# Large convolution as 64x64 quarters of TensorE's array, added up from two PSUM banks

## The chip, the cores and the metric

The kernel runs on all 8 cores of one Trainium2 chip, and every core does the same work on its own share. The metric is the device time of the slowest core in microseconds. Engines: TensorE (PE, with its weight loads as PEld), VectorE (DVE), ScalarE (ACT), GpSimd (POOL), SyncE (SP, which mostly issues DMAs).

## What is computed

A metaformer block on x of (16, 96, 56, 56): two depthwise convolutions with batch norm, a binarised feed-forward layer, window attention, and a mixture of experts. The change touches the first of these, where a 31x31 and a 5x5 kernel run over every channel:

```python
x = x + _L0_conv_ref(_ln_c(x), w_large, gamma_large, beta_large, w_small, gamma_small, beta_small)
...
def _dw_conv_bn(x, w, gamma, beta):
    C = x.shape[1]; k = w.shape[-1]; p = k // 2
    y = jax.lax.conv_general_dilated(x, w, window_strides=(1, 1), padding=((p, p), (p, p)), feature_group_count=C)
    mean = jnp.mean(y, axis=(0, 2, 3), keepdims=True)
    var = jnp.var(y, axis=(0, 2, 3), keepdims=True)
    return (y - mean) * jax.lax.rsqrt(var + EPS) * g + b
```

## The kernel before

The program has stages that follow one another with barriers between: norm statistics over x (`norm_statistics`), the convolution (`convolve`), and then feed-forward, attention and experts, which the change leaves alone. Every core convolves all 16 images of 96 channels, since the batch norm needs them.

In `convolve` the channels come in turn, c = 0 to 95, two making a pair n. For the large kernel an image is cut into blocks of 8 rows by 16 columns (TR = 8, TC = 16). The 128 pixels of a block lie on the partitions, and the blocks (4 block columns of 7 block rows of 16 images, 448 in all) are the columns of a matmul. A block reaches its neighbours by (a, b): a from -2 to 2 block rows, b from -1 to 1 block columns, 15 shifts. For each there is one 128x128 matrix of taps. The partition of a pixel is 8 times its column in the block plus its row, and the outputs stand in the opposite order of columns. So the two halves of partitions are the two halves of the block's columns, and a matrix for b = 1 or b = -1 has one quarter of 64x64 that is all zeros, since the taps reach only 15 columns. Values are kept as two f16 halves (hi, lo), so each shift is three products (`three_products`, L513 to L516): hi taps with hi x, hi taps with lo x, lo taps with hi x. A channel's 45 matmuls add up in one PSUM bank, `large[:, c % 2]`. The small kernel works alike on whole rows, with 15 matmuls (`small_kernel`, L532).

Order on the engines. Each engine's list is written by `staggered`: at step s the stages run on channel s less their lag (PREPARE 0, MOVE 1, SPREAD 3, CONVOLVE 4, MOMENTS 5, VARIANCE 6, FINISH 7). PE runs `large_kernel(c)` and then `small_kernel(c)` (L558 to L560), and after each pair one product for averages (L566). ScalarE spreads the hi taps into `matrices` (L588), and copies a channel's result from PSUM into y in two pieces of 336 and 112 columns (L609, L610); the second is masked by `in_tile`, since the last block column is half outside the image. VectorE spreads the lo taps (L678), takes `bn_stats` of y (L686) and of the small result (L688), normalises x (L657, L661, L666) and scales the finished rows (L751). SP moves x into tiles (L423), the result into rows (L410), and loads small_taps (L128) and x (L136); ScalarE's queue loads taps (L121).

Semaphores that matter: `large_made` counts large channels that PE has finished; `y_copied` counts pieces copied out, and PE waits for it before it writes a bank again (L523); `stats` lets y be overwritten; `hi_spread` and `lo_spread` let PE start a channel. `matrices` and the banks are double, so all of this has one channel's time.

Of the kernel before, what the change touches and what calls it, by code (L numbers as in the profile page):

```python
# [27 lines left out]
B, C, HW = 16, 96, 56  # L28
ROWS = HW // 2
PITCH = 72  # L30
PIX = PITCH + HW
COLS = B * ROWS
# [5 lines left out]
LARGE_AT = TC * STEP + TR  # L38
RUN = 3 * TC * STEP
LINE = RUN + (TC - 1) * STEP + TR  # L40
STRIDE = 2 * PITCH
SMALL_RUN = 2 * STRIDE + PIX
SMALL_LINE = SMALL_RUN + PIX
# [95 lines left out]
def norm_statistics(nc, x_pix, w_large, w_small, lines, small_lines, pix_mean, pix_rstd, tiles_set, tile_x, ident,  # L139
# [11 lines left out]
    with nc.cleanup_on_exit(), ExitStack() as ctx:  # L151
# [28 lines left out]
        @block.sync  # L180
        def _(sp):
            sp.dma_start(wl[:], w_large).then_inc(w_loaded, 16)
            sp.dma_start(ws[:], w_small).then_inc(w_loaded, 16)
            for n in range(CHUNKS):

                before(sp, summed, n - XRING + 1)
                before(sp, squared, n - XRING + 1)
                if n < XRING:
                    sp.dma_start(x_in[:, n % XRING], x_pix[n]).then_inc(x_loaded[n % XRING], 16)
                else:  # L190
                    for parity in range(2):
                        rows = slice(PITCH * parity, PITCH * parity + HW)
                        sp.dma_start(x_in[rows, n % XRING], x_pix[n, rows]).then_inc(x_loaded[n % XRING], 16)
            load_pair(sp, x_pix, channel_buffers, 0)
            sp.wait_ge(lines_stored, 64)
            load_taps(sp, lines, channel_buffers, 0)
            load_small_taps(sp, small_lines, channel_buffers, 0)
            for n in range(1, PLACES):
                load_pair(sp, x_pix, channel_buffers, n)
            for c in range(1, RING):  # L200
                load_taps(sp, lines, channel_buffers, c)
            for n in range(1, SMALL_RING):
                load_small_taps(sp, small_lines, channel_buffers, n)

        @block.scalar
        def _(act):
# [101 lines left out]
def convolve(nc, x_pix, x_rev, lines, small_lines, bn_scale, bn_shift, x1, ln_total, ln_total_sq, pix_mean, pix_rstd, tiles_set,  # L308
# [4 lines left out]
    with nc.cleanup_on_exit(), ExitStack() as ctx:  # L313
# [33 lines left out]
        lost = sb("p2_lost", [PIX, 4])  # L347
        off = sb("p2_off", [PIX, 4])
        offset = sb("p2_offset", [PIX, PARTS, 2])
        large = ps("p2_large", [PIX, 2, 512])  # L350
        small = ps("p2_small", [PIX, 2, 512])
        means = ps("p2_means", [PIX, 512])
        placed, last_squares_summed = sem("p2_biases_placed"), sem("p2_last_squares_summed")
        params_loaded, average_made, masks_made, tile_mask_made, eps_set, rows_cleared, sums_cleared = (
            sem(f"p2_{n}") for n in ("params", "average_made", "masks_made", "tile_mask_made", "eps_set", "rows_cleared", "sums_cleared"))
# [39 lines left out]

        by_slot = lambda t: t.rearrange("p (s r m) -> p m s r", m=TR // 2, r=RBLOCKS)

        def rows_moved(eng, n, parities):

            eng.wait_ge(y_copied, 4 * n + 4)  # L400
            before(eng, large_done, 2 * (n - ROWS_PAIRS) + 2)
            source, to = y[:, n % Y_PAIRS, :, :], y_rows[:, n % ROWS_PAIRS, :, :, :]
            per, per_to = Y_PAIRS * 2 * COLS, ROWS_PAIRS * TR * SLOT_RUN
            for j in range(CBLOCKS):
                cols = min(TC, HW - TC * j)
                for e in parities:
                    rows = bass.AP(source.tensor, source.offset + (TR * (TC - cols) + e) * per + j * BROW,
                                   [[2 * per, cols * TR // 2], [COLS, 2], [1, SLOT_RUN]])
                    place = PITCH * e + HW - TC * j - cols
                    eng.dma_start(bass.AP(to.tensor, to.offset + place * per_to, [[per_to, cols], [1, TR * SLOT_RUN]]),  # L410
                                  rows).then_inc(y_moved[n % Y_PAIRS], 16)
# [15 lines left out]
        def _(sp):  # L427
# [2 lines left out]

            def move_to_tiles(n):
                tiles_moved(sp, n, (0, 1) if n > 0 else (0,))

            def load_next(n):

# [76 lines left out]
        def _(pe):  # L512
# [5 lines left out]
            def large_kernel(c):  # L518
                n, v = c // 2, c % 2
                pe.wait_ge(hi_spread, c + 1)  # L520
                pe.wait_ge(lo_spread, c + 1)
                pe.wait_ge(x_moved[n % RING], MOVES * 16 * (n // RING + 1))
                before(pe, y_copied, c - 1, 2)  # L523
                out = large[:, c % 2, 0:COLS].rearrange("p (j n) -> p j n", n=BROW)
                hi, lo = (tile_x[:, n % RING, :, v, half, :] for half in range(2))
                for k, (a, b) in enumerate(BLOCK_SHIFTS):
                    cols = lambda s, t: t[:, max(0, s[1]):CBLOCKS + min(0, s[1]), max(0, s[0]) * B:(RBLOCKS + min(0, s[0])) * B]
                    mm = three_products(cols((-a, -b), out), matrices[:, c % 2, 0, a + 2, b + 1, :], matrices[:, c % 2, 1, a + 2, b + 1, :],
                                        cols((a, b), hi), cols((a, b), lo), k == 0, k == len(BLOCK_SHIFTS) - 1)
                mm.then_inc(large_made, 1)  # L530

            def small_kernel(c):  # L532
# [38 lines left out]
        def _(act):  # L571
            def halves(n):
                act.wait_ge(normed, n + 1)
                before(act, conv_done, 2 * (n - RING) + 2)
                act.activation(halves_of_x(n, 0), by_block(norm[:]), ACT.Copy).then_inc(hi_made, 1)  # L575
                if n == 0:
                    high_of(0)
                    tiles_moved(act, 0, (1,))

            def spread_high(c):  # L580
                if c > 0:
                    high_of(c)

            def high_of(c):
# [11 lines left out]
            def copy_large(c):  # L596
# [6 lines left out]
                if n >= Y_PAIRS:  # L603
                    act.wait_ge(stats, (n - Y_PAIRS + 1) * 5)
                    act.wait_ge(y_moved[n % Y_PAIRS], MOVES * 16 * (n // Y_PAIRS))
                end = (CBLOCKS - 1) * BROW
                by_batch = lambda t: t.rearrange("p (j r b) -> p j b r", r=RBLOCKS, b=B)
                by_row = lambda t: t.rearrange("p (j b r) -> p j b r", r=RBLOCKS, b=B)
                act.activation(by_row(y[:, n % Y_PAIRS, v, 0:end]), by_batch(large[:, c % 2, 0:end]), ACT.Copy).then_inc(y_copied, 1)  # L609
                act.activation(y[:, n % Y_PAIRS, v, end:COLS].rearrange("p (b r) -> p b r", b=B),  # L610
                               large[:, c % 2, end:COLS].rearrange("p (r b) -> p b r", b=B),
                               ACT.Identity, scale=in_tile[:, 0:1]).then_inc(y_copied, 1)

            def copy_small(c):
                n, v = c // 2, c % 2
# [36 lines left out]
        def _(dve):  # L652
# [10 lines left out]
            def low_halves(n):  # L663
                before(dve, conv_done, 2 * (n - RING) + 2)
                dve.wait_ge(hi_made, n + 1)
                dve.tensor_tensor(halves_of_x(n, 1), by_block(norm[:]), halves_of_x(n, 0), ALU.subtract).then_inc(lo_made, 1)  # L666
                if n == 0:
                    low_of(0)

            def spread_low(c):  # L670
                if c > 0:
                    low_of(c)

            def low_of(c):
# [2 lines left out]
                before(dve, large_made, c - 1)  # L677
                dve.tensor_copy(spread_to(c, 1), every_shift(c, 1)).then_inc(lo_spread, 1)  # L678

            def moments(c):  # L680
                n, v = c // 2, c % 2
                if c == C - 1:
                    scale_large(PAIRS - 2)
                dve.wait_ge(y_copied, 2 * c + 2)
                before(dve, averaged, n)
                dve.bn_stats(part[:, 12 * v:12 * v + 6], y[:, n % Y_PAIRS, v, :]).then_inc(stats, 1)  # L686
# [1735 lines left out]
```

## Time and profile before

| | |
|---|---|
| median of the runs shown | 1758.63 us (1755.94 to 1761.33, 2 runs) |
| profiled execution, its own time | 1749.74 us |
| its span, slowest core (core 6) | 1747.1 us |
| PE busy | 1548.9 us, 89% |
| PEld busy | 1058.2 us, 61% |
| VectorE, ScalarE, GpSimd busy | 1291.5, 1044.7, 499.6 us |
| large matmuls (L514, L515, L516) | from 124.9 to 876.1 us |

The profile is one execution on the slowest core. Busy time of an engine is the union of its instructions; matmuls are pipelined, so each is recorded longer than the distance to the next one, and the distance between starts is the better measure of what one costs. A line such as L514 can be that of a helper that both kernels use; the names (`p_large`, `p_small`) tell them apart.

### The profile page before, as it was taken

What the parts mean: (1) busy time and instruction counts of PE and PEld (TensorE: products, weight loads), DVE (VectorE), ACT (ScalarE), POOL (GpSimd) and SP (SyncE); (2) the same over time, 40 slices, a digit from 0 to 9 for tenths busy, and PEclk for the clock granted to TensorE, in tenths of its full rate; (3) what the DMA queues carried; (4) which work ended last, traced back from release to release, by engine and by line L of the source; (5) the groups of instructions that cost most, each with busy time, mean ns of one, the idle gap of its engine ahead of it and who ended that gap; (6) DMA issues with size and microseconds to landing.
All of it is one profiled execution on the core that took longest, in us unless ns stands there. A gap on an engine that the chain in (4) does not pass through costs nothing. (4 is left out here: it accounts for less than half of the span.)

```text
span 1747.1 us, 35587 instructions; the slowest of 8 cores (1730.2 to 1747.1 us)
## 1 busy us (share of the span) xinstructions
PE 1548.9 (89%) x13036; PEld 1058.2 (61%) x13036; DVE 1291.5 (74%) x2497; ACT 1044.7 (60%) x1545; POOL 499.6 (29%) x665
## 2 busy tenths in 40 slices
PE   6859999898999999999969799388888885889998
PEld 2327777676777777777745355256666663746665
DVE  6866777576677667677569788778888885758887
ACT  3635555454555555555556499277777774667776
POOL 1000222121222222222278200224444444413333
PEclk8989999999999999999989899778888886579999
DMA  8899999999999999999500000000000000012121
GB/s 247 239 231 226 240 223 233 202 233 211 240 220 239 232 230 235 238 232 230 131 5 1 1 1 1 0 2 2 2 2 2 2 3 1 2 47 70 53 70 42
DMA packets 150126, 210.66 MB, mean 121 GB/s; under 512 B 64132, under 2 KB 112968, under 8 KB 149826
## 3 DMA queue, kind: packets, MB, share of 16 engines
q1 hardware_dynamic: 120972, 113.70, 28.0%
q10 hardware_dynamic: 28982, 94.69, 23.0%
q8 instruction: 105, 1.72, 0.4%
q14 instruction: 67, 0.55, 0.1%
HBM read 178.03 MB, written 3.80 MB: 104 GB/s over the span
## 5 line engine op out<-in xcount | busy, mean ns | idle before, releaser
L514 PE MATMUL p_large<-tile_x,p_matrices 128*128 128x240 f16 (+5 forms) x1440 | 424.6, 295 | 3.4 <-DMA tile_x<-p_pix_x 3.4
L515 PE MATMUL p_large<-tile_x,p_matrices 128*128 128x240 f16 (+5 forms) x1440 | 424.6, 295 | 0.0
L516 PE MATMUL p_large<-tile_x,p_matrices 128*128 128x240 f16 (+5 forms) x1440 | 424.5, 295 | 0.0
L487 POOL TENSOR_TENSOR x<-x,p_small_part 128x336 f32<-128x336 f32 x47 | 43.0, 915 | 569.6 <-ACT p_small_part L642 545.4
L588 ACT ACTIVATE p_matrices<-taps 128x1920 f16<-128x1920 f16 x96 | 172.3, 1795 | 39.4 <-issue 37.4
L514 PEld LDWEIGHTS p_large<-tile_x,p_matrices 128*128 128x128 f16 x1440 | 144.8, 101 | 51.4 <-issue 3.5
L516 PEld LDWEIGHTS p_large<-tile_x,p_matrices 128*128 128x128 f16 x1440 | 140.9, 98 | 48.3
L515 PEld LDWEIGHTS p_large<-tile_x,p_matrices 128*128 128x128 f16 x1440 | 140.9, 98 | 47.8
L1804 POOL TENSOR_TENSOR a_p_lo<-a_p_f,a_p_hi 128x384 f16<-128x384 f32 x128 | 114.2, 913 | 165.7 <-ACT a_p_f L1671 164.9
L686 DVE BATCH_NORM_STATS2 p_part<-p_y 128x6 f32<-128x448 f32 x96 | 60.2, 627 | 125.6 <-PE p_means L566 78.9
L2255 DVE TENSOR_TENSOR m_h_lo<-m_h,m_h_hi 128x1176 f16<-128x1176 f32 x64 | 129.0, 2016 | 32.3 <-ACT m_h_hi L2245 32.3
L514 PE MATMUL p_small<-p_pix_x,small_taps 128*128 128x336 f16 (+2 forms) x480 | 127.0, 280 | 26.9 <-DMA small_taps<-small_lines 14.4
L515 PE MATMUL p_small<-p_pix_x,small_taps 128*128 128x336 f16 (+2 forms) x480 | 134.5, 280 | 0.0
L609 ACT ACTIVATE p_y<-p_large 128x336 f32<-128x336 f32 x96 | 42.5, 443 | 143.2 <-PE p_large L516 142.2
L516 PE MATMUL p_small<-p_pix_x,small_taps 128*128 128x336 f16 (+2 forms) x480 | 119.2, 279 | 0.0
L678 DVE COPY p_matrices<-taps 128x1920 f16<-128x1920 f16 x96 | 109.5, 1141 | 0.0
L2275 POOL TENSOR_TENSOR x<-x,m_y 96x392 f32<-96x392 f32 x64 | 65.7, 1026 | 153.1 <-DVE m_y L2263 153.1
L620 ACT ACTIVATE p_y_small<-p_small,p_in_image 128x448 f32<-128x448 f32 x96 | 60.9, 635 | 71.1 <-PE p_small L516 68.2
L642 ACT ACTIVATE p_small_part<-p_y_small,p_offset,p_gain 128x168 f32<-128x168 f32 x96 | 61.0, 691 | 67.8 <-DVE p_offset L746 67.8
L2241 ACT ACTIVATE m_h<-m_y 128x1176 f32<-128x1176 f32 x64 | 73.7, 1151 | 39.9 <-PE m_y L2216 39.8
L688 DVE BATCH_NORM_STATS2 p_part<-p_y_small 128x6 f32<-128x448 f32 x96 | 59.3, 618 | 44.7 <-ACT p_y_small L620 44.7
L666 DVE TENSOR_TENSOR p_pix_x<-p_norm,p_pix_x 128x896 f16<-128x896 f32 x48 | 52.4, 1092 | 51.7 <-ACT p_pix_x L575 51.7
(355 smaller groups left out, 4122.5 us busy)
## 6 DMA issues: line engine op xcount, KB each, us to landing
taps<-lines ACTq DMA_DIRECT2D x186, 480.0 KB, 8.7
x_c<-in_x_pix SPq DMA_DIRECT2D x48, 448.0 KB, 8.7
small_taps<-small_lines SPq DMA_DIRECT2D x48, 416.0 KB, 7.0
tile_x<-p_pix_x SPq DMA_DIRECT2D x285, 56.0 KB
p_x_in<-in_x_pix SPq DMA_DIRECT2D x40, 392.0 KB
m_gates<-gates SPq DMA_DIRECT2D x16, 588.0 KB, 4.1
x<-in_x_rev SPq DMA_DIRECT2D x12, 672.0 KB, 10.0
p_y_rows<-p_y SPq DMA_DIRECT2D x285, 21.0 KB
```

The source lines that it names most:

```text
L514: pe.matmul(out, t_hi, hi, start=first, stop=False)
L515: pe.matmul(out, t_hi, lo, start=False, stop=False)
L516: return pe.matmul(out, t_lo, hi, start=False, stop=last)
L588: act.activation(spread_to(c, 0), every_shift(c, 0), ACT.Copy).then_inc(hi_spread, 1)
L620: act.activation(y_small[:, n % SMALL_PAIRS, v, :], small[:, c % 2, 0:COLS], ACT.Identity, scale=in_image[:, 0:1]).then_inc(small_copied, 1)
L642: act.activation(by_slot(small_part[:, n % PARTS, v, :]), slots, ACT.Identity, scale=gain[:, n % PARTS, 2 * v + 1:2 * v + 2], bias=offset[ ...
L678: dve.tensor_copy(spread_to(c, 1), every_shift(c, 1)).then_inc(lo_spread, 1)
L686: dve.bn_stats(part[:, 12 * v:12 * v + 6], y[:, n % Y_PAIRS, v, :]).then_inc(stats, 1)
L1804: pool.tensor_tensor(p_lo[:, u, bank].rearrange("p h q -> p (h q)"), p_f[:, u, bank], p_hi[:, u, bank].rearrange("p h q -> p (h q)"), ALU. ...
L2241: act.activation(h[:, u], y1[:, u, :, 0:TILE], ACT.Gelu, scale=1.0 / W_SCALE).then_inc(active[u], 1)
L2255: dve.tensor_tensor(h_lo[:, s % 4], h[:, u], h_hi[:, s % 4], ALU.subtract).then_inc(lo_made[u], 1)
L2275: pool.tensor_tensor(tile_of(T * i + v), tile_of(T * i + v), y[:, u, :], ALU.add).then_inc(added[u], 1)
```

## The change

The large kernel's matrices are used as four quarters of 64 rows by 64 columns. Quarter (rows, to) takes x from one half of the partitions and adds to one half of the outputs. Straight quarters (rows = to) add up in one PSUM bank, crossed ones in another, so `large` has four banks for two channels. The quarter that is all zeros for b = 1 or -1 is left out; in the array's order of outputs this is a straight one. The order of shifts is now a outside and b inside, with the three products of each shift next, and the quarters innermost. ScalarE copies the crossed bank into y, and VectorE adds the straight one (`add_straight`, at the head of `moments`). Ahead of the convolution SP loads taps of two channels and small taps of one pair instead of three and two; the rest is issued after the first tiles have been moved. Channel 1's taps are spread right after pair 1 has been halved.

```diff
-        large = ps("p2_large", [PIX, 2, 512])
+        large = ps("p2_large", [PIX, 2, 2, 512])
...
-            for n in range(1, PLACES):
-                load_pair(sp, x_pix, channel_buffers, n)
-            for c in range(1, RING):
-                load_taps(sp, lines, channel_buffers, c)
-            for n in range(1, SMALL_RING):
-                load_small_taps(sp, small_lines, channel_buffers, n)
+            load_pair(sp, x_pix, channel_buffers, 1)
+            load_taps(sp, lines, channel_buffers, 1)
...
                 tiles_moved(sp, n, (0, 1) if n > 0 else (0,))
+                if n == 0:
+                    load_taps(sp, lines, channel_buffers, 2)
+                    load_small_taps(sp, small_lines, channel_buffers, 1)
...
-                for k, (a, b) in enumerate(BLOCK_SHIFTS):
...
-                    mm = three_products(cols((-a, -b), out), matrices[:, c % 2, 0, a + 2, b + 1, :], matrices[:, c % 2, 1, a + 2, b + 1, :],
-                                        cols((a, b), hi), cols((a, b), lo), k == 0, k == len(BLOCK_SHIFTS) - 1)
+                by_rows = {b: [a for a, s in BLOCK_SHIFTS if s == b] for b in (0, -1, 1)}
+                for k, a in enumerate(by_rows[0]):
+                    for b in (0, -1, 1):
+                        for x_half, t_half in ((hi, 0), (lo, 0), (hi, 1)):
...
+                            for rows, to in ((0, 0), (1, 1), (0, 1), (1, 0)):
+                                if b and rows == to and rows == (b == 1):
+                                    continue
+                                out = large[HALF_TILE * to:HALF_TILE * (to + 1), c % 2, rows != to, 0:COLS].rearrange("p (j n) -> p j n", n=BROW)
+                                part = slice(HALF_TILE * rows, HALF_TILE * (rows + 1))
...
+                                mm = pe.matmul(cols((-a, -b), out), matrices[part, c % 2, t_half, a + 2, b + 1, HALF_TILE * to:HALF_TILE * (to + 1)],
+                                               cols((a, b), x_half)[part], start=first, stop=end,
+                                               skip_group_check=True)
...
-                act.activation(by_row(y[:, n % Y_PAIRS, v, 0:end]), by_batch(large[:, c % 2, 0:end]), ACT.Copy).then_inc(y_copied, 1)
...
+                act.activation(full_blocks(y[:, n % Y_PAIRS, v]), full_banked(large[:, c % 2, 1]), ACT.Copy).then_inc(y_crossed, 1)
+                act.activation(end_block(y[:, n % Y_PAIRS, v]), end_banked(large[:, c % 2, 1]),
+                               ACT.Identity, scale=in_tile[:, 0:1]).then_inc(y_crossed, 1)
...
+            def add_straight(c):
+
+                n, v = c // 2, c % 2
+                dve.wait_ge(y_crossed, 2 * c + 2)
+                full, last = full_blocks(y[:, n % Y_PAIRS, v]), end_block(y[:, n % Y_PAIRS, v])
+                dve.tensor_tensor(full, full, full_banked(large[:, c % 2, 0]), ALU.add).then_inc(y_copied, 1)
+                dve.scalar_tensor_tensor(last, end_banked(large[:, c % 2, 0]), in_tile[:, 0:1], last, ALU.mult, ALU.add).then_inc(y_copied, 1)
...
+                add_straight(c)
                 dve.wait_ge(y_copied, 2 * c + 2)
```

On PE, where the first large kernel follows the small one, before (`x12` stands for twelve alike in a row; the last number is the partitions and columns of the output):

```order
L516 MATMUL p_small<-p_pix_x,small_taps 128x96
L514 MATMUL p_large<-tile_x,p_matrices 128x448
L515 MATMUL p_large<-tile_x,p_matrices 128x448
L516 MATMUL p_large<-tile_x,p_matrices 128x448
L514 MATMUL p_large<-tile_x,p_matrices 128x4x96
L515 MATMUL p_large<-tile_x,p_matrices 128x4x96
L516 MATMUL p_large<-tile_x,p_matrices 128x4x96
```

The same place on PE in the changed kernel:

```order
L523 MATMUL p_small<-p_pix_x,small_taps 128x96
L545 MATMUL p_large<-tile_x,p_matrices 64x448 x12
L545 MATMUL p_large<-tile_x,p_matrices 64x336 x18
L545 MATMUL p_large<-tile_x,p_matrices 64x4x96 x12
L545 MATMUL p_large<-tile_x,p_matrices 64x3x96 x18
```

Three products of b = 0 have become twelve matmuls, and the six of b = -1 and b = 1, which stood further down, eighteen right behind.

On VectorE, at the end of a pair, before (`p_part` takes statistics, `p_pix_x` the low halves, `p_matrices` the low taps):

```order
L686 BN_STATS p_part<-p_y 128x6
L688 BN_STATS p_part<-p_y_small 128x6
L692 TENSOR_TENSOR p_part<-p_part 128x8
L666 TENSOR_TENSOR p_pix_x<-p_norm,p_pix_x 128x2x4x112
L678 COPY p_matrices<-taps 128x1920
```

The same place on VectorE in the changed kernel:

```order
L701 TENSOR_TENSOR p_y<-p_y,p_large 128x336
L702 SCALAR_TENSOR_TENSOR p_y<-p_large,p_in_tile,p_y 128x112
L711 BN_STATS p_part<-p_y 128x6
L713 BN_STATS p_part<-p_y_small 128x6
L717 TENSOR_TENSOR p_part<-p_part 128x8
L682 TENSOR_TENSOR p_pix_x<-p_norm,p_pix_x 128x2x4x112
L694 COPY p_matrices<-taps 128x1920
```

Two adds stand ahead of the first statistics, and the rest keeps its order.

On SP, around the start of the convolution, before (the branches are the border of the stages):

```order
L136 DMA x_c<-in_x_pix 128x896
L121 DMA taps<-lines 128x1x1920 x4
L128 DMA small_taps<-small_lines 128x4x416
L151 UNCONDITIONAL_BRANCH
L426 UNCONDITIONAL_BRANCH
L457 DMA p_scale<-in_bn_scale 128x192
L457 DMA p_shift<-in_bn_shift 128x192
L136 DMA x_c<-in_x_pix 128x896
L423 DMA tile_x<-p_pix_x 64x1x448 x3
L423 DMA tile_x<-p_pix_x 32x1x448
L136 DMA x_c<-in_x_pix 128x896
```

The same place on SP in the changed kernel:

```order
L122 DMA taps<-lines 128x1x1920 x2
L152 UNCONDITIONAL_BRANCH
L430 UNCONDITIONAL_BRANCH
L464 DMA p_scale<-in_bn_scale 128x192
L464 DMA p_shift<-in_bn_shift 128x192
L137 DMA x_c<-in_x_pix 128x896
L427 DMA tile_x<-p_pix_x 64x1x448 x3
L427 DMA tile_x<-p_pix_x 32x1x448
L122 DMA taps<-lines 128x1x1920 x2
L129 DMA small_taps<-small_lines 128x4x416
L137 DMA x_c<-in_x_pix 128x896
```

Two loads of taps and one of small taps have moved past the border, the two parameter loads, one x load and SP's share of the first tiles.

## Rows read from the trace of the kernel before

**Rows 1.** Spans and clocks of the cores: span, mean granted clock.

```profile
core 6: 1747.1 us, clock 0.919
```

**Rows 2.** Windows: length, busy us (instructions) of each engine, clock, DMA share, GB/s.

```profile
300.00:400.00 100.00, 92.11 (x719) 66.83 (x718) 67.25 (x148) 49.58 (x71) 20.68 (x35) 0.97 1.05 219
...
600.00:700.00 100.00, 100.00 (x794) 73.29 (x793) 70.55 (x150) 55.21 (x79) 22.55 (x36) 1.00 1.01 232
...
118.00:870.00 752.00, 734.17 (x5785) 536.50 (x5784) 514.37 (x1084) 397.20 (x564) 172.31 (x274) 0.99 0.99 225
```

**Rows 3.** Waits of PE in the convolution: us in total, times, longest us.

```profile
PE p_small L514 <- DMA small_taps<-small_lines: 14.4, 3, 6.6
...
PE p_large L514 <- DMA tile_x<-p_pix_x: 3.4, 1, 3.4
```

**Rows 4.** Timeline of PE, one channel and the second next: start us, us, instruction.

```profile
600.90 0.35 PE L514 MATMUL p_large<-tile_x,p_matrices 128*128 128x448 f16 x1
601.09 0.35 PE L515 MATMUL p_large<-tile_x,p_matrices 128*128 128x448 f16 x1
...
606.61 0.27 PE L515 MATMUL p_large<-tile_x,p_matrices 128*128 128x240 f16 x1
606.72 0.27 PE L516 MATMUL p_large<-tile_x,p_matrices 128*128 128x240 f16 x1
606.82 0.35 PE L514 MATMUL p_small<-p_pix_x,small_taps 128*128 128x448 f16 x1
...
616.29 0.35 PE L514 MATMUL p_large<-tile_x,p_matrices 128*128 128x448 f16 x1
```

**Rows 5.** Timeline of PE in attention; longer windows merge more matmuls into one row.

```profile
1158.58 0.29 PE L1559 MATMUL a_scores<-rel_bias,spread 128*128 128x294 f16 x1
1158.80 0.20 PE L1569 MATMUL a_scores<-a_k,a_q 32*49 32x49 f16 x2
...
1158.80 0.28 PE L1569 MATMUL a_scores<-a_k,a_q 32*49 32x49 f16 x12
...
1158.80 0.65 PE L1569 MATMUL a_scores<-a_k,a_q 32*49 32x49 f16 x24
1159.38 0.21 PE L1535 MATMUL a_bank_b<-wv,a_t_hi 128*64 128x48 f16 x1
```

**Rows 6.** Groups by line and form: count, busy us, mean ns of one.

```profile
L1569 PE MATMUL a_scores<-a_k,a_q 32*49 32x49 f16 x1536 | 40.8, 194 | 2.8
...
L1535 PEld LDWEIGHTS a_bank_b<-wv,a_t_hi 128*64 128x64 f16 x256 | 24.0, 114 | 0.8 <-issue 0.3
```

**Rows 7.** Timeline of PE in attention, first and last of ten matmuls with 64-column weights.

```profile
1159.50 0.19 PE L1535 MATMUL a_bank_b<-wv,a_t_hi 128*64 128x48 f16 x1
...
1159.79 0.19 PE L1535 MATMUL a_bank_b<-wv,a_t_hi 128*64 128x48 f16 x1
```

**Rows 8.** Timelines of VectorE and ScalarE over two channels; in brackets idle before, releaser.

```profile
600.15 0.63 DVE L686 BATCH_NORM_STATS2 p_part<-p_y 128x6 f32<-128x448 f32 x1 [0.73 <-ACT p_y L610]
601.77 0.63 DVE L688 BATCH_NORM_STATS2 p_part<-p_y_small 128x6 f32<-128x448 f32 x1 [0.99 <-ACT p_y_small L620]
...
608.97 0.63 DVE L686 BATCH_NORM_STATS2 p_part<-p_y 128x6 f32<-128x448 f32 x1 [1.41 <-PE p_means L566]
...
607.87 0.43 ACT L609 ACTIVATE p_y<-p_large 128x336 f32<-128x336 f32 x1
608.20 0.35 ACT L610 ACTIVATE p_y<-p_large,p_in_tile 128x112 f32<-128x112 f32 x1
```

**Rows 9.** Groups by line on VectorE.

```profile
L1749 DVE TENSOR_TENSOR a_less<-a_scores,a_most 128x588 f32<-128x588 f32 x64 | 49.1, 767 | 1.7
L751 DVE SCALAR_TENSOR_TENSOR x<-p_y_rows,p_gain,x 128x168 f32<-128x168 f32 x96 | 46.2, 527 | 3.8 <-DMA p_y_rows<-p_y 3.8
```

**Rows 10.** Timeline of PE, the first large matmul.

```profile
124.93 0.35 PE L514 MATMUL p_large<-tile_x,p_matrices 128*128 128x448 f16 x1 [3.43 <-DMA tile_x<-p_pix_x]
```

**Rows 11.** DMA queues from 200 to 300 us: packets, MB, share of 16 engines.

```profile
q8 instruction: 6, 0.10, 0.5%
```

## The prediction before the result was known

> **What bounds the kernel now.** I read the spans and clocks first: the slowest core takes 1747.1 us [rows 1]. The times of engines by stretch come next. In the convolution TensorE (PE) is busy all the time where nothing is late (100.00 of 100 us from 600 on, clock 1.00, the higher of its two levels), and the DMA queues are as full as PE: share 1.01 there, 1.05 between 300 and 400 [rows 2]. VectorE is busy 514 of the stage's 752 us, ScalarE 397. So two resources stand at their limit together; PE sets the pace, and where DMA falls behind, PE waits: 14.4 us in three waits for small_taps, and 3.4 us once for tile_x at the start [rows 3].
>
> The timeline of PE gives one channel. Large starts at 600.90, small at 606.82; two channels later large starts at 616.29 [rows 4]. So large takes 5.92 us and a channel 15.39/2 = 7.70 us; the rest is small and the averages. Per product a shift (a, b) multiplies (4-|b|)(7-|a|)16 columns: 448+2x384+2x320 = 1856 for b = 0, 336+2x288+2x240 = 1392 for each b = ±1, 4640 in all, 13,920 with three products. 5.92 us over them is 0.425 ns a column, and neighbouring matmuls stand that far apart (0.19 us for 448, 0.10 to 0.11 for 240 [rows 4]): the columns are the whole cost, and the loads of weights are hidden.
>
> **What leaving quarters out is worth.** A product of b = 0 becomes four matmuls of 64 rows by 64 columns, one of b = ±1 three: 5x4+10x3 = 50 quarters for 60, times three products 150 matmuls and 150 loads for 45 each. A quarter is bound to its place: its x rows lie on one half of the partitions and its outputs on one half. Each crossed quarter stays for every shift, 3x4640 = 13,920 columns; only the straight ones shrink, to 3x(1856+1392) = 9,744. What counts is the fullest quarter, so if all four run side by side, large still streams 13,920 columns: 5.92 us, gain 0. Leaving a straight quarter out only lets it stand idle.
>
> **Do the four run side by side?** The attention stage has small tiles: scores multiplies 32 rows into 64 columns, alternating between the column halves. Two such matmuls fit in 0.20 us, and twelve of 49 columns in 0.28 [rows 5], where one is recorded as 0.19 [rows 6]: the starts of the twelve lie within 0.10 us, while one after another eleven steps of 49x0.425 = 21 ns need 0.23. So tiles of both kinds overlap there. I take full overlap.
>
> **Entering and leaving tiles.** From the last 128x128 matmul to the first tile 0.22 us pass, of which its 294 columns take 0.125: 0.09 lost. From the start of the last scores matmul (the row's end at 1159.45, less 0.19) to the next shape 0.12 pass, 0.02 of them columns: 0.10 lost, 0.09 if the last lasts 0.18 [rows 5]. Now small and large follow each other without a gap. The small kernel and the averages stay 128x128, so there is one way in and one out per channel, but for the first two: 94 x (0.09+0.09) = **+16.9 us**. Zero would be the lower end, if a gap were overlapped.
>
> **Loads and issue.** Matmuls with loads of 64 columns follow each other every 32 ns (nine steps from 1159.50 to 1159.79) [rows 7], though each load is recorded as 114 ns [rows 6], so loads overlap matmuls on the same tile. 150 x 32 = 4.8 us fits under 5.92; so do four for 320 columns (128 under 136 ns) and three for 240 (96 under 102), but closely. Bounds of what a group may lose: 0, as in the long streams of [rows 4], or 32-48x0.425 = 12 ns as in [rows 7], x45x96 = 52 us. The streams here are 100 to 190 ns long, nearest to those of [rows 4]: I take **+2 us**.
>
> A page of the skill speaks against the change here: the Trainium skill, "TensorE: Matmul & The Clock Gate" (LDWEIGHTS), puts a load at its columns over 1.2 GHz, 53 ns for 64. By it 150 loads one after another would be an estimated 8.0 us a channel, and the kernel some 200 us slower; the 32 ns of [rows 7] disagree, unless loads of four tiles hinder each other.
>
> **Two adds on VectorE.** ScalarE's two copies stay (0.43 and 0.35 us [rows 8]) but read the crossed bank; VectorE adds 336 and 112 elements from the straight bank. No row has this add. An add from PSUM of 588 elements takes 767 ns, 1.3 ns each; the strided L751 takes 527 for 168, 3.1 each [rows 9]. So 448 elements cost 0.58 to 1.41 us a channel; the strides here are regular, and I take 0.8. VectorE then works 514+77 = 591 of some 770 us. The add goes ahead of bn_stats; behind it wait the other bn_stats (L688), low_halves and spread_low. In one channel of a pair L688 waits 0.99 us for ScalarE's small copy anyway, in the other the first bn_stats waits 1.41 us for the averages [rows 8], and the add fits there. PE needs y_copied only when it reuses the bank a channel later, over 5 us of slack. Were that cover gone, 96 x 0.8 = 77 us would show; I take **+0.8**, once, at the stage's end. SP moves rows out after y_copied, so small_taps and x_c queued behind it start up to 0.8 us later.
>
> **Waits for DMA, and the start.** The three waits for small_taps come from full queues. PE asks for 0.18 us less per channel by then, 25 to 40 channels: 4.5 to 7 us of relief, against three times 0.8 us of later issue. Ends: all 14.4 gone, or 2.4 more; I take **-3**. At the start two taps loads and one of small_taps move behind SP's first tile_x; that may free some of the 3.43 us wait [rows 10] or delay the second tile_x by their issue. I take 0 of -3.4 to +3. ScalarE and VectorE spread channel 1 earlier, in time they are idle; nothing waits for it before.
>
> **Sum:** 16.9+2+0.8-3 = +16.7, 1766.4 us against the profiled execution's own 1749.74. That execution is 8.9 us under the median of the runs shown, 1758.63; for a median of runs I forecast 1758.6+16.7 = **1775 us**.
>
> **Rivals.**
> - *Weight loads show (slower).* If a tile's load starts only when its matmul is done, each of 45 groups exposes 32 ns: 1.44 us x 96 = +138, 1913 us. For: four loads must fit into one group, with 6 to 8 ns to spare. Against: the 32 ns at which load and matmul overlap on one tile [rows 7]. It decides from 39.5 ns per pair on (5.92 us/150). By the skill's page above it would be worse. Chance 0.13, often with a part of the price only.
> - *Instructions or issue are late (slower).* PE fetches 6 blocks of instructions in 100 us [rows 11], in 13 channels of 120 loads and matmuls; with 330 it is 1.27 blocks a channel, 122 in all, through full queues. At up to 1 us each that is +122; with little of it and some of the 52 us above, +20 to +80. Chance 0.08.
> - *VectorE or SP falls behind*: the 77 us above, 1852. Chance 0.03.
> - *Two of the four quarters run in turn.* Each product takes twice its columns: 5.92 us x 96 = +568, 2343. Against: the twelve starts within 0.10 us [rows 5]. Chance 0.02.
> - *Gaps are absorbed and the waits vanish.* -14.4 and -3.4 against 0 to 16.9: 1741 to 1766, the change doing nothing. Chance 0.14.
> - *Time goes by the number of quarters (faster).* 50 for 60 would cut large by 0.99 us, 95 us in all, 1664. Against: the fullest quarter still has all its columns, and the DMA share is over 1.0 already [rows 2] with bytes unchanged, so most would turn into waits. Chance 0.05. The Trainium skill, "TensorEngine Tiling (Array Packing)" (Theoretical Speedup), counts speedups by the number of tiles; no run here shows that for unequal tiles.
>
> **How the numbers follow.** The main case, 1766 to 1795, has 0.55. About 2% (35 us) is what a measurement of this kernel can tell from no change: limits 1723 and 1794. Faster: 0.05, the last rival. Slower: 0.13+0.08+0.03+0.02 less what of the issue rival stays inside 2%, 0.25. Within: 0.70. The range 1748 to 1840 holds the main case, most of the absorbed one, and the smaller parts of the loads and issue rivals, 0.80 together.
>
> **What would show it.** In the profile after: large from its first to last matmul still about 5.9 to 6.1 us, the channel 7.85 to 7.95; crossed tiles spaced by their columns; 0.09 us gaps at small's start and end; share of PE still near full in the stage; VectorE's adds 0.5 to 0.6 and 0.2 to 0.3 us, and PE not waiting for y. It is wrong if large is shorter than 5.7 us (tiles do not cost what their columns cost), or longer than 6.5 (loads, issue or overlap).

## The result and the profile after

The changed kernel takes 1878.88 us (1875.27 to 1882.48, two runs) against 1758.63: the ratio is 1.070, 95% interval [1.064, 1.075]. It is slower by 120 us; 17 were forecast, and the time lies above the range. All times and ratios here are of executions in the faster of the chip's two states.

Spans first: the slowest core, to be read beside [rows 1].

```profile
core 0: 1880.7 us, clock 0.912
```

The windows of the same stretches as in [rows 2] (length, then busy us and instructions of PE, PEld, DVE, ACT and POOL, then clock, DMA share and GB/s):

```profile
118.00:870.00 752.00, 671.70 (x13276) 520.82 (x13275) 487.81 (x1079) 336.80 (x475) 143.85 (x228) 0.96 0.88 198
300.00:400.00 100.00, 86.21 (x1660) 64.58 (x1656) 57.73 (x129) 42.24 (x60) 18.78 (x30) 0.93 0.94 191
600.00:700.00 100.00, 91.99 (x1830) 72.24 (x1831) 65.73 (x152) 46.68 (x66) 22.60 (x36) 0.97 0.84 194
```

No engine is full now: PE fell from 100.00 to 91.99 in the window from 600, VectorE did not rise, and the DMA share went down from 1.01 to 0.84. So something else is waited for, and the waits of PE in the convolution name it (us in total, times, longest us):

```profile
PE p_large L545 <- issue: 70.7, 45, 4.3
PE p_small L521 <- DVE p_pix_x L682: 12.1, 1, 12.1
PE p_small L523 <- issue: 9.8, 3, 3.4
PE p_small L521 <- issue: 5.7, 2, 3.1
PE p_small L522 <- issue: 2.8, 2, 1.8
```

"Issue" is time in which PE waited for nothing that the profile shows: the four such rows make 89.0 us in 52 waits. (The 12.1 us for p_pix_x lie at the start of the stage; before, they were 12.5.) The three waits for small_taps of [rows 3] are gone. A timeline of PE shows channels with such a wait and without (start us, us, instruction, idle before):

```profile
600.53 2.85 PE L545 MATMUL p_large<-tile_x,p_matrices 64*64 64x288 f16 x74 [1.70 <-issue]
...
605.00 0.37 PE L584 MATMUL p_means<-p_part,p_average 128*128 128x32 f32 x2
605.30 6.11 PE L545 MATMUL p_large<-tile_x,p_matrices 64*64 64x448 f16 x150
611.34 0.36 PE L521 MATMUL p_small<-p_pix_x,small_taps 128*128 128x448 f16 x1
...
612.99 0.21 PE L523 MATMUL p_small<-p_pix_x,small_taps 128*128 128x96 f16 x1
613.12 6.11 PE L545 MATMUL p_large<-tile_x,p_matrices 64*64 64x448 f16 x150
...
621.15 6.11 PE L545 MATMUL p_large<-tile_x,p_matrices 64*64 64x448 f16 x150
```

Where nothing is late, the large kernel takes 6.04 us (605.30 to 611.34) and a channel (621.15-605.30)/2 = 7.93 us, against 5.92 and 7.70 in [rows 4]. That alone is 0.23 x 96 = 22 us, near what was forecast. The other 100 us are in the waits, and behind them. What happens behind a long wait is shown here, first as a timeline, then as windows inside it:

```profile
280.34 0.21 PE L522 MATMUL p_small<-p_pix_x,small_taps 128*128 128x96 f16 x1
283.87 0.22 PE L523 MATMUL p_small<-p_pix_x,small_taps 128*128 128x96 f16 x1 [3.32 <-issue]
...
284.30 7.79 PE L545 MATMUL p_large<-tile_x,p_matrices 64*64 64x448 f16 x150
```

```profile
276.00:280.00 4.00, 4.00 (x85) 3.34 (x79) 2.85 (x9) 2.28 (x5) 0.66 (x1) 1.00 0.98 144
...
284.30:288.00 3.70, 3.70 (x50) 2.47 (x51) 3.39 (x10) 2.26 (x2) 0.00 (x0) 0.54 0.97 238
288.00:292.00 4.00, 4.00 (x108) 3.44 (x102) 1.74 (x2) 0.00 (x0) 0.00 (x0) 1.00 0.87 174
```

PE stood still for 3.32 us, and then the granted clock is 0.54, mostly the lower of its two levels (1.2 instead of 2.4 GHz); four microseconds later it is 1.00 again. The same 150 matmuls take 7.79 us instead of 6.11. So this wait is paid for twice.

What PE waits for follows from where the waits lie. The records of PE on core 0 (loads, matmuls, and the sequencer's own, such as its waits for semaphores) were counted in order. 47 distances from one load or matmul to the next are over 0.6 us within the convolution. All 47 come after record 187 of a run of 256. The other seven cores have 42 to 47 such distances each, all but two at the same place. Seven of core 0's, with the last transfer on the instruction queue (q8) that ended before PE went on:

```
last start, distance, records so far, mod 256, q8 transfer from, to, PE goes on after its end
  127.94  2.74    699  187   128.08   129.27  1.41
  137.47  1.14    955  187   135.98   137.28  1.33
  143.60  3.82   1211  187   144.59   145.89  1.53
  250.12  3.71   5051  187   251.33   252.59  1.24
  280.34  3.52   6075  187   281.61   282.54  1.32
  428.41  1.43  11195  187   427.06   428.29  1.55
  637.22  1.47  18875  187   636.16   637.38  1.31
```

In all 47, PE goes on 1.2 to 1.8 us after a block of instructions has landed. The queue's row, of the window of [rows 11], has 13 blocks of 16 KB in 100 us where there were 6:

```profile
q8 instruction: 13, 0.21, 1.0%
```

Over the whole execution the queue carries 184 blocks after and 105 before:

```profile
q8 instruction: 184, 3.01, 0.7%
...
q8 instruction: 105, 1.72, 0.4%
```

PE has 47,229 records after and 27,069 before, which is 184.5 and 105.7 times 256: the blocks are PE's instructions.

So the theory is this. PE's instructions come in blocks of 256 over the DMA queues. The change lets PE use up a block in some 6 us (330 loads and matmuls a channel, 120 before). Through queues that are 80 to 100% busy, the next block is often not there in time. Its rivals are a cost of tiles or loads by themselves, VectorE's added work, and the changed order of loads at the start.

### The profile page after: what moved, and what is told of

Read it like the earlier page. It is cut to its first block and busy times, and to the rows that moved or that the text cites. A ratio compares the mean times of both kernels' runs of the same rounds, so it can differ in the third digit from the quotient of the medians.

```text
span 1880.7 us, 55939 instructions; the slowest of 8 cores (1845.9 to 1880.7 us)
## 1 busy us (share of the span) xinstructions
PE 1609.3 (86%) x23116; PEld 1138.4 (61%) x23116; DVE 1348.1 (72%) x2689; ACT 1046.6 (56%) x1545; POOL 499.6 (27%) x665
## 5 line engine op out<-in xcount | busy, mean ns | idle before, releaser
L545 PE MATMUL p_large<-tile_x,p_matrices 64*64 64x288 f16 (+5 forms) x14400 | 609.6, 301 | 70.7 <-issue 70.7
L545 PEld LDWEIGHTS p_large<-tile_x,p_matrices 64*64 64x64 f16 x14400 | 492.7, 107 | 168.7 <-issue 88.0
L701 DVE TENSOR_TENSOR p_y<-p_y,p_large 128x336 f32<-128x336 f32 x96 | 48.3, 503 | 179.0 <-ACT p_y L627 179.0
L521 PE MATMUL p_small<-p_pix_x,small_taps 128*128 128x336 f16 (+2 forms) x480 | 133.0, 292 | 17.9 <-DVE p_pix_x L682 12.1
L522 PE MATMUL p_small<-p_pix_x,small_taps 128*128 128x336 f16 (+2 forms) x480 | 139.4, 290 | 2.8 <-issue 2.8
L523 PE MATMUL p_small<-p_pix_x,small_taps 128*128 128x336 f16 (+2 forms) x480 | 125.6, 291 | 9.9 <-issue 9.8
L247 PE MATMUL p_total<-p_x_in,ident 128*128 128x448 f32 x136 | 62.1, 597 | 29.9 <-DMA p_x_in<-in_x_pix 29.7
L521 PEld LDWEIGHTS p_small<-p_pix_x,small_taps 128*128 128x128 f16 x480 | 48.9, 102 | 61.0 <-issue 42.8
L2270 ACT ACTIVATE m_h_hi<-m_h 128x1176 f16<-128x1176 f32 x64 | 75.7, 1183 | 2.0
```

What stands on the lines that cost most here:

```text
L247: mm = pe.matmul(total[:, 0:COLS], ident[:], x_in[:, n % XRING, c], start=(n + c == 0), stop=False)
L521: pe.matmul(out, t_hi, hi, start=first, stop=False)
L522: pe.matmul(out, t_hi, lo, start=False, stop=False)
L523: return pe.matmul(out, t_lo, hi, start=False, stop=last)
L545: mm = pe.matmul(cols((-a, -b), out), matrices[part, c % 2, t_half, a + 2, b + 1, HALF_TILE * to:HALF_TILE * (to + 1)], cols((a, b), x_hal ...
L2270: act.activation(h_hi[:, s % 4], h[:, u], ACT.Copy).then_inc(hi_made[u], 1)
```

## The experiments

Ratios are to the kernel before on the same chip; us are (ratio-1) x 1758.6. Waits for issue are those of large_kernel and small_kernel on the slowest core (the averages' own, 1.6 to 2.9 us, are left out).

| kernel | loads + matmuls a channel | DMA share, 118 to 870 us | waits for issue, us | ratio [95%] | us |
|---|---|---|---|---|---|
| before | 120 | 0.99 | none | 1 | |
| e6, before with the new start | 120 | 1.00 | none | 0.999 [0.995, 1.003] | -2 |
| e2, column halves | 210 | 0.99 | 0.6 | 1.007 [1.004, 1.011] | +13 |
| e9, every second channel | 225 (mean) | 0.99 | 6.3 | 1.011 [1.008, 1.014] | +19 |
| e8, b = 0 whole | 240 | 1.00 | 0.2 | 1.013 [1.008, 1.017] | +22 |
| e1, before with cuts | 324 | 0.89 | 74.2 | 1.058 [1.050, 1.067] | +102 |
| after | 330 | 0.88 | 89.0 | 1.070 [1.064, 1.075] | +120 (medians) |
| e7, after, half the taps | 330 | 0.68 | 4.8 | 1.006 [1.003, 1.009] | +10 |
| e3, after, an eighth | 330 | 0.47 | 3.2 | 0.999 [0.997, 1.002] | -1 |
| e4, before, an eighth | 120 | 0.47 | none | 0.986 [0.980, 0.992] | -25 |

**e1: many instructions, no tiles.**

```diff
-                    mm = three_products(cols((-a, -b), out), matrices[:, c % 2, 0, a + 2, b + 1, :], matrices[:, c % 2, 1, a + 2, b + 1, :],
-                                        cols((a, b), hi), cols((a, b), lo), k == 0, k == len(BLOCK_SHIFTS) - 1)
+                    for x_half, t_half in ((hi, 0), (lo, 0), (hi, 1)):
...
+                        for j in range(1 if first else CBLOCKS - abs(b)):
+                            one = slice(0, CBLOCKS) if first else slice(j, j + 1)
...
+                            mm = pe.matmul(to[:, one], matrices[:, c % 2, t_half, a + 2, b + 1, :], of[:, one],
+                                           start=first, stop=end, skip_group_check=True)
```

> The kernel before, whole 128x128 array, one bank, no second add: only each product of the large convolution is cut by block column, so a channel has 147 + 15 matmuls and as many loads, 324 instructions instead of 120 (after: 330). Instruction supply: at 324 a channel a block of 256 lasts 6 to 6.5 us and TensorE waits for issue in about as many places as after (30 to 50 waits, 40 to 100 us), time 1830 to 1880; if the 128-column loads themselves show, the large run gets longer than 5.9 us in channels without a wait, a block lasts longer, and the waits for issue shrink accordingly. Tiles (mode switches and quarters cost the time): no tiles here, so about the time before, 1755 to 1775, and no waits for issue. VectorE's added work costs the time: none here, so 1755 to 1775.

Measured 1.058, 1858 us. The waits of PE in the convolution:

```profile
PE p_large L534 <- issue: 59.0, 38, 4.6
...
PE p_small L516 <- issue: 6.2, 3, 3.0
PE p_small L514 <- issue: 5.6, 3, 2.0
...
PE p_small L515 <- issue: 3.4, 2, 1.9
```

There is no tile, no second bank, no second add, and the start is the old one. Most of the loss is there all the same, with the same kind of waits. The cuts themselves cost little, as channels without a wait show:

```profile
596.14 6.33 PE L534 MATMUL p_large<-tile_x,p_matrices 128*128 128x448 f16 x147
604.20 6.33 PE L534 MATMUL p_large<-tile_x,p_matrices 128*128 128x448 f16 x147
612.04 6.33 PE L534 MATMUL p_large<-tile_x,p_matrices 128*128 128x448 f16 x147
```

Two channels take 15.90 us (596.14 to 612.04), 7.95 each, which over 96 channels is 24 us more than the 7.70 of [rows 4]. The other 78 are the waits and what follows them.

**e2: tiles and switches, fewer instructions.**

```diff
+                    for x_half, t_half in ((hi, 0), (lo, 0), (hi, 1)):
...
+                        for to in range(2):
+                            half = slice(PIX // 2 * to, PIX // 2 * (to + 1))
+                            mm = pe.matmul(cols((-a, -b), out)[half], matrices[:, c % 2, t_half, a + 2, b + 1, half], cols((a, b), x_half),
+                                           start=first, stop=k == len(BLOCK_SHIFTS) - 1 and t_half == 1, skip_group_check=True)
```

> The kernel before with every product as two 128x64 column halves: tiles and mode switches as after, one bank, no second add, nothing left out, but 210 instructions a channel instead of 330. Instruction supply: a block of 256 lasts 9.7 us, the longest that a block took after was about 11 us from when it was wanted, so at most a few waits for issue (under 10 us), and the time is 1758.6 + 17 for the switches and up to 10, 1765 to 1790. Tiles and weight loads cost in proportion to the pairs added (45 of 105): 1758.6 + 45/105 x 120 = 1810. VectorE's second add costs the time: as before, 1750 to 1765, with no more than the switches' 17.

Measured +13 us, no more than the 17 forecast for the switches. PE is full again, and so are the DMA queues:

```profile
600.00:700.00 100.00, 100.00 (x1344) 78.24 (x1344) 66.95 (x143) 53.67 (x76) 22.60 (x36) 1.00 1.00 229
```

Twice the large matmuls of before, in tiles, cost no more than the way in and out was forecast to. A cost in proportion to the pairs, 1810, is out.

**e3 and e4: fewer bytes in the queues.** The same edit in both kernels:

```diff
+        if c < RING:
...
+        else:
+            eng.dma_start(taps[c % RING][0:2 * TR, half, :], bass.AP(lines.tensor, lines.offset + (half * C + c) * LINE,
+                                                                     [[STEP, 2], [1, TR], [1, RUN]])).then_inc(t_loaded[c % RING], 16)
```

> The changed kernel with the taps of channels 3 to 95 loaded for 16 of 128 partitions only (the rest keeps older taps, so the large convolution of these channels is not the reference's). TensorE's instructions are the same. Instruction supply held up by full DMA queues: the instruction blocks arrive in 1 to 3 us, waits for issue fall from 89 us to under 15, large runs take 5.85 us throughout, and the time is 1745 to 1785. Instruction supply too slow by itself, whatever the queues carry: waits stay over 60 us, 1850 to 1880. Weight loads, tiles or VectorE: no change from fewer bytes but what transfers held up, 1850 to 1880.

> The kernel before with the taps of channels 3 to 95 loaded for 16 of 128 partitions only (the rest keeps older taps, so the large convolution of these channels is not the reference's): the control for the changed kernel with the same loads. All theories: the 14 us of waits for transfers go and a little of the clock comes back, 1735 to 1752. The difference of the two kernels with small loads is then the price of the change without the queues: instruction supply held up by queues says 17 to 40 us, every other theory about the 120 that it is with full loads.

PE executes the same instructions in e3 as after. The waits of PE there and its windows:

```profile
PE p_large L549 <- issue: 3.2, 2, 2.4
```

```profile
118.00:870.00 752.00, 748.46 (x15614) 595.94 (x15618) 576.30 (x1265) 393.74 (x559) 170.65 (x270) 1.00 0.47 122
...
600.00:700.00 100.00, 100.00 (x2121) 79.60 (x2121) 76.67 (x168) 54.10 (x76) 22.61 (x36) 1.00 0.43 113
```

All 330 instructions a channel, all tiles and all of VectorE's adds are there, and PE is full at clock 1.00. So it is what the queues carry that makes the blocks late. e4 came out below its forecast of 1735 to 1752, at 1732.7 us. The two small-load kernels differ by 0.9995-0.986 = 0.0135, 24 us with some 12 either way: that is the change without its instruction supply, against 19.7 in the prediction (16.9+2+0.8).

**e7: a dose in between.** Half of the partitions instead of an eighth (`[0:8 * TR, ...]`).

> The changed kernel with the taps of channels 3 to 95 loaded for 64 of 128 partitions only (the rest keeps older taps, so the large convolution of these channels is not the reference's): the step between full loads (89 us of waits for issue, DMA share 0.86) and loads of an eighth (3 us, 0.47). Instruction blocks held up by what the queues carry: the DMA share is 0.65 to 0.75, blocks are late by less and in fewer places, 3 to 30 us of waits, 1757 to 1800. If only a full queue holds them up: as with an eighth, 1752 to 1760. If the eighth helped in another way (ScalarE's issue of the loads, say, which is there in all three): 1850 or more.

The waits for issue are 4.8 us, at a DMA share of 0.68:

```profile
PE p_large L549 <- issue: 2.7, 4, 1.5
...
PE p_small L527 <- issue: 2.1, 1, 2.1
```

The time is +10 us. Between shares of 0.68 and 0.88 the waits go from 5 to 89 us, so the loss does not grow evenly with the share in these three kernels. Of the 11 us over e3 only 1.6 are waits for issue; where the rest lies is not shown.

**e5 and e9: quarters in odd channels only**; even ones go whole into the crossed bank.

```diff
+                if c % 2 == 0:
+                    whole = large[:, c % 2, 1, 0:COLS].rearrange("p (j n) -> p j n", n=BROW)
+                    for k, (a, b) in enumerate(BLOCK_SHIFTS):
+                        mm = three_products(cols((-a, -b), whole), matrices[:, c % 2, 0, a + 2, b + 1, :], matrices[:, c % 2, 1, a + 2, b + 1, :],
+                                            cols((a, b), hi), cols((a, b), lo), k == 0, k == len(BLOCK_SHIFTS) - 1)
...
```

> The changed kernel with quarters in odd channels only; even ones go whole into the bank that ScalarE copies, and VectorE adds nothing for them. On average 225 instructions a channel, a block lasts 8.8 us, but 6 us while a quarter channel runs. Instruction supply: a block that is late by up to 4 us in a quarter channel is caught up in the whole channel behind it, so waits for issue are 0 to 25 us instead of 89, and the time is 1758.6 + 48 x 0.18 for the switches + 0 to 30, 1755 to 1795. Any cost that goes with each quarter or each channel in quarters (tiles, weight loads, VectorE's add): half of the 120 us, 1815 to 1820.

> Quarters in odd channels only, run again for a firmer time than 1772.2 and 1782.0. Instruction supply by blocks: 1770 to 1785, a third of the loss or less; a cost that goes with each channel in quarters: 1815 to 1820.

For the even channels VectorE copies two single columns in place of the two adds. e5 gave 1772.2 and 1782.0 us, too few for an interval. e9 is the same kernel again, +19 us where half of the loss would be +60, and with 6.3 us of waits for issue. That the loss is so much less than half rules out a price of this size per quarter or per add. It fits a late block that is caught up in the whole channel behind it.

**e8: fewer quarters for the same work.** The products of b = 0 have no zero quarter, so they need none; they go whole into the straight bank.

```diff
+                        if b == 0:
+                            pe.matmul(cols((-a, -b), whole), matrices[:, c % 2, t_half, a + 2, b + 1, :], cols((a, b), x_half),
+                                      start=k == 0 and begin, stop=False, skip_group_check=True)
+                            continue
```

> The changed kernel with the 15 products of b = 0, which have no zero quarter, done whole into the straight bank, and only those of b = -1 and 1 in three quarters: 240 instructions a channel (before 120, half column 210, cut 324, after 330), the second bank, VectorE's add, the mode switches and the zero quarters left out all stay. Instruction supply: a block lasts 8.4 us, so few blocks are late, 0 to 20 us of waits for issue, and the time is 1758.6 + 17 + 0 to 20, 1765 to 1795. A cost for each quarter (weight loads, tiles): 90 of 150 of the 120 us, about 1830. VectorE's add and the second bank: all of it, about 1880. Faster than before by the zero quarters left out: under 1740.

The kernel takes +22 us, with 0.2 us of waits for issue in the large kernel:

```profile
PE p_large L547 <- issue: 0.2, 1, 0.2
```

It keeps 90 of 150 quarters, the second bank, VectorE's adds and the switches, and yet about 100 of the 120 us go with 90 instructions less a channel. What is left is near the forecast cost. It is no faster than before. Its 90 quarters leave out 30 zero ones, and still take what the columns of the full crossed quarters cost, 3x2x1392x0.425 ns = 3.55 us, and the way out, 3.68 us from 707.87 to 711.55:

```profile
707.87 3.75 PE L547 MATMUL p_large<-tile_x,p_matrices 64*64 64x336 f16 x90
711.55 0.36 PE L521 MATMUL p_small<-p_pix_x,small_taps 128*128 128x448 f16 x1
```

**e6: the new start alone**, in the kernel before.

```diff
-            for n in range(1, PLACES):
-                load_pair(sp, x_pix, channel_buffers, n)
...
+            load_pair(sp, x_pix, channel_buffers, 1)
+            load_taps(sp, lines, channel_buffers, 1)
```

> The kernel before with the changed order of the first loads and the early spread of channel 1 alone. If this part is worth nothing beside the rest: 1753 to 1760, the first large matmul about 2 us earlier and the waits for small_taps no fewer. If it is what removed the 14.4 us of waits for small_taps transfers: 1743 to 1750. If it hurts the start (a load that is now behind the moves to tiles comes late): 1765 or more, with a wait for taps or small_taps in the first channels.

The ratio is 0.999 [0.995, 1.003]. The first large matmul comes 6 us earlier (118.8 for 124.9; 2 were expected), and soon PE waits for as long, 7.4 us for the spread taps (waits up to 300 us):

```profile
PE p_large L513 <- DVE p_matrices L679: 7.4, 1, 7.4
PE p_small L513 <- DMA small_taps<-small_lines: 6.0, 1, 6.0
```

In the whole stage the waits for small_taps are 14.0 us in three, against 14.4 before, so the new start is not what removed them. This part is worth nothing that can be measured, and it costs nothing. No kernel here beats the one before with the whole computation done.

**When a block is late.** The table is made from the records of PE and of q8 between 300 and 600 us. It has the time from PE's first instruction of a block to the start of the next block's transfer (medians), and how long PE takes to use up a block:

```
kernel   blocks   transfer starts after, us   PE needs for 256, us (least of the blocks)
before     19        1.66                       15.5
e2         31        2.62                        9.0
e8         34        2.62                        7.9
e7         49        1.30                        4.9
e3         50        0.24                        4.8
e1         42        3.28                        5.1
after      42        3.95                        5.1
```

The transfer takes about 1.3 us, and PE goes on 1.4 us behind it, so 2.7 us come on top. In after, a block of median pace needs 3.95+2.7 = 6.7 us, against 5.1 us for the block that is used up fastest and, where nothing is late, some 6.3 for most (e3): it comes late. Not all do, as 47 of the stage's 126 borders between blocks have a distance over 0.6 us. In e1 it is 6.0 against 5.1, in e8 5.3 against 7.9, in e7 and e3 4.0 and 2.9 against 4.9 and 4.8. Each kernel stands on the side of its waits.

## Why the prediction was wrong, step by step

- **What bounds the kernel** held: PE and the DMA queues are both full. The prediction did not carry over to its sum that a third traffic, PE's own instructions, goes through those queues.
- **Leaving quarters out is worth 0** held. From the start of large to the start of small it is 6.04 us, of which the last 0.2 are from the last quarter's start to small; the columns of the full crossed quarters, 5.92 us, set it.
- **Four side by side** held: 150 quarters take the time that 45 whole products took.
- **Entering and leaving**: the way in is 0.13 us from small's last matmul to the first quarter (612.99 to 613.12), where 0.04 is usual; with the way out, large 6.04 for 5.92, that is 0.21 us a channel where 0.18 were forecast. Over 94 channels this is 20 us for 16.9.
- **Loads and issue (+2 us): this step failed.** Its half on loads held: from the first start to the last are 5.84 us (6.11 less the last one's 0.27), 39 ns a pair, and in channels without a wait nothing shows. Its half on issue was put at nothing in the sum. The rivals had it, "Instructions or issue are late", with 122 blocks, up to 1 us each, and a chance of 0.08. The count was near (the stage has 126 borders). The runs show 89 us of waits for issue, with 47 blocks that are late by more than the 0.6 us, the longest wait 4.3 us. So the rival's +122 and the measured +120 agree by chance: fewer blocks are late, each by more, and the clock behind them adds to it. The rows of before could not show a wait, since a block lasted 15.5 us there. The bound should have been made from the time in which a block is used up, 5 to 6 us, against the landing time of other transfers in the same queues (in the page of before, taps land 8.7 us after they are issued, though they are far larger). By that comparison a chance of 0.08 was too small.
- **The Trainium skill**, "Runtime: NRT & Kernel Launch" (Instruction fetch mechanics), says that instructions are refilled in blocks of 16 KB, 256 each, and that crossing a border is "mostly hidden". The blocks agree with this trace (0.21 MB in 13, and the waits over 0.6 us lie at borders of 256 records only). That it is hidden holds at 15.5 us a block, and at 6 us with a DMA share of 0.47 (3.2 us of waits); at 6 us with a share of 0.88 it does not, with 89 us.
- **The Trainium skill**, "TensorE: Matmul & The Clock Gate" (LDWEIGHTS), which the prediction weighed, makes a load of 64 columns an estimated 53 ns. The 39 ns a pair, with nothing exposed, disagree with such loads one after another, as [rows 7] did.
- **VectorE's adds** held: they take 503 and 327 ns, 0.83 us for 0.8, and no wait of PE is for y:

```profile
L701 DVE TENSOR_TENSOR p_y<-p_y,p_large 128x336 f32<-128x336 f32 x96 | 48.3, 503 | 179.0 <-ACT p_y L627 179.0
L702 DVE SCALAR_TENSOR_TENSOR p_y<-p_large,p_in_tile,p_y 128x112 f32<-128x112 f32 x96 | 31.4, 327 | 0.0
```

- **Waits for DMA (-3)** was too small: all 14.4 us of small_taps went. In e2, e8 and e6, where PE is not held up, 10 to 14 us of them stay. So with PE slower, this was no gain but a consequence.

The stage adds up. The group of large matmuls runs from its first to its last start, in after and in e3:

```profile
L545 PE MATMUL p_large<-tile_x,p_matrices x14400: 259/296/580, 122.6 to 1007.0; 64*64 64x240 f16 x49, 64*64 64x288 f16 x48, 64*64 64x384 f16 x35, 64*64 64x320 f16 x29
```

```profile
L549 PE MATMUL p_large<-tile_x,p_matrices x14400: 259/296/578, 123.2 to 883.4; 64*64 64x288 f16 x48, 64*64 64x240 f16 x47, 64*64 64x384 f16 x33, 64*64 64x320 f16 x31
```

884.4 us in after, 760.2 in e3 and 751.2 before. After against e3 is +124.2: 85.8 more waits for issue, and 38.4 left. The clock of the stage is 0.96 for 1.00, and a large run behind a long wait took 7.79 us. PE's matmuls in the stage are the same 15,889 in both, so their distances can be compared one by one: without the waits they are 38.5 us longer in after, and 25 of these lie in the 473 distances that fall into stretches at the lower level of the clock. For the other 13 no cause is shown.

**Left open:** why blocks come later after (3.95 us, DMA share 0.88) than before (1.66 us at 0.99), and behind which queue's packets they wait. A kernel with the same bytes in another order or on other queues was not tried. That the share alone decides is not shown, as blocks start later at 0.88 than at 0.99.

## What to carry to other kernels

Count an engine's instructions as traffic: 256 of PE's records, nearly all of them loads and matmuls, are one block, and the time in which PE uses it up must exceed the time in which a transfer gets through the queues as full as they are. Here 8 us a block cost 0.2 us of waits with the DMA queues full (e8), 6 us a block cost 4.8 us at a share of 0.68 (e7), and the 6 us at 0.88 cost 7% of the kernel. Cutting matmuls into tiles multiplies instructions, so cut only those products that have something to leave out, and only if the fullest tile gets shorter (no kernel here had such a product).

## What was not expected of the hardware

- PE waits up to 4.3 us for a block of its instructions, always at the same place of 256, and it goes on 1.2 to 1.8 us after the block has landed.
- After a stop of 3.3 us the granted clock is 0.54 for 3.7 us, mostly the lower level, which costs another 1.7 us (7.79 for 6.11).
- 147 loads of 128 columns, each with a matmul of 80 to 112 columns (the first has 448), take 6.33 us on the whole array (e1), the last one's 0.2 among them, 42 ns a pair. The 13,920 columns alone take 5.92 us, so there too nearly all of the loads is hidden.
- Full queues cost the kernel before only 25 us (e4, -25 with half of the DMA share gone): what looked like a second bound beside PE was mostly covered by PE's own work.
